# A fifth buffer for the exponentials, the value products three units behind, and VectorE's row maxima ahead of its low part

## The chip, the cores and the metric

One core of a Trainium2 chip runs the whole program. The metric is the device time of one execution in microseconds; three executions of the kernel before took 2961.27 to 2963.13 us, with a median of 2962.86 us. One more execution was profiled, and all rows below come from it: it took 2963.2 us, and the profile covers a span of 2961.4 us of these, so that 1.8 us lie around the span.

## What is computed

The reference is one block with two halves, on `x` of 2 batches, 2048 tokens and 512 columns. What the change touches is the first half, a causal attention with 16 heads of 32 columns, four heads sharing one key and value head:

```python
attn = jnp.einsum('bikgd,bjkd->bkgij', qg, k) * scale
attn = jnp.where(causal, attn, jnp.finfo(dt).min)
p = jax.nn.softmax(attn.astype(jnp.float32), axis=-1).astype(dt)
out = jnp.einsum('bkgij,bjkd->bikgd', p, v).reshape(b, t, H * D)
...
x = x + ga * attention(layernorm(x) * (1 + ca) + sa)
x = x + gb * ffn(layernorm(x) * (1 + cb) + sb)
```

The second half is a soft mixture of 16 experts; its code is the same before and after.

## The kernel before, in words

The program runs its two batches one after the other, each in four phases that end with a barrier of all engines (`end_phase`): normalise `x` and turn it; projections and attention; output projection and the two norms; the mixture.

**The attention of one batch** is a list of 320 units, 20 to a head (`UNITS`, `NU`, `UT`). A unit is two tiles of 128 keys against up to 512 queries, so that its scores are 1024 columns wide, or 896 and 384 where the diagonal cuts them. All engines walk through the same list in a fully unrolled loop, each in its own queue, held together by counting semaphores. For unit `u`:

- **TensorE** (`attend`, line 1616, and `scores`, `values`) does in step `u`: the scores of unit `u + 2` into one of two PSUM places (line 1588), which need the exponentials of unit `u` to have been read out (line 1582); then, for the head two ahead, two matmuls of raw scores for the row maxima (`score_rows`, line 1546), into a ring of three PSUM banks, where an item waits until VectorE has read the item three before it (`ring_free`, line 1569); then the value products of unit `u - LAG`, with `LAG = 2` (line 1610), which need the low part of that unit (lines 1602 and 1604).
- **ScalarE** (line 826) takes the exponential of unit `u` into float32 buffer `u % 4` of `p32`. It first waits for the scores and, at line 825, for the value products of unit `u - 4`, which read that buffer last; this is set up by an early increment of 4 on `pv_done` (line 1503).
- The exponential is used in two halves: `p_hi` is a view of the upper 16 bits of `p32`, and the **low part** `p32 - p_hi` is a subtraction of two SBUF operands into `p_lo`, made by GpSimd (line 674) or VectorE (line 1187). `ON_POOL` says by whom: in a head that still has maxima to prepare, VectorE has the units whose number ends in 2, 5 or 8, and GpSimd the rest; in the last two heads VectorE has three of five.
- **VectorE** does in step `u`: its low part, if the unit is one of its own, and then the two row maxima of the step (`take_maximum`, line 1165). In the steps 9 and 10 of heads 4, 8 and 12 it also splits a group's outputs (`split_outputs`, lines 1206 and 1209).
- **GpSimd** adds and scales a head's outputs (`normalise`, lines 659 and 662) seven steps after the head's last unit, ahead of that step's low part.

```python
for u in range(UT + LAG):                 # TensorE
    if u + 2 < UT: scores(u + 2)
    ...   # the row maxima's matmuls of step u
    if u >= LAG: values(u - LAG)
```

**The residual.** In the third phase GpSimd adds the attention's output, tile by tile, to `x_st`, a copy of the batch's `x` (line 691). SyncE loads `x_st` whole (line 480) before the attention begins, into memory that the turned `x` of the projections (`x_t`) held, and GpSimd waits for it once, on `ld_xr` (line 685).

Of the kernel before, what the change touches and what calls it, by code (L numbers as in the profile page):

```python
# [21 lines left out]
P = 128  # L22
# [11 lines left out]
NCH = T // 512  # L34
LAG = 2
QC = T // 4
# [126 lines left out]
def program(nc, x, wq, bq, wk, bk, wv, bv, wo, gamma, beta, mu, scale, w1, b1, w2, b2, cond, wmod, cos_tab, sin_tab, out):  # L163
# [5 lines left out]
    with keep:  # L169
# [3 lines left out]
        def sem(name):  # L173
# [94 lines left out]

        p_hi = p32[:, :, :].bitcast(BF16)[:, :, 1:4 * BANK:2]
        ctx.close()  # L270
# [46 lines left out]

        ld_c, ld_small, ld_wmod, ld_mu, ld_x, ld_w, ld_xr, ld_parts, st_parts = (
            sem(n) for n in ("ld_c", "ld_small", "ld_wmod", "ld_mu", "ld_x", "ld_w", "ld_xr", "ld_parts", "st_parts"))
        ld_b2, b2_clear, b2_split = sem("ld_b2"), sem("b2_clear"), sem("b2_split")  # L320
# [83 lines left out]
        def _(sp):  # L404
# [30 lines left out]
            with sp.Fori(0, B) as b:  # L435
# [43 lines left out]
                stack_chunk(*before)  # L479
                load(x_st, x[b].rearrange("(t p) d -> p t d", p=P), ld_xr)  # L480
                for g in range(HKV):
                    for h in range(G):
                        if g * G + h + AHEAD - 1 < H:
                            maxima_stored(g * G + h + AHEAD - 1)
                        if g + 2 < HKV:
# [6 lines left out]
                            settle(sp)  # L492
                end_phase(sp, b, 1)

                def fetch_mu(e):
# [85 lines left out]
        def _(pool):  # L581
# [44 lines left out]
            with pool.Fori(0, B) as b:  # L626
# [38 lines left out]
                def attend():  # L665
                    for u in range(UT):
                        for n, j in ended(u - 5 - LAG):
                            if j == 3:
                                normalise(n)
                        if ON_POOL[u]:  # L670

                            w = width(UNITS[u % NU][1])
                            pool.wait_ge(exp_done, b * UT + u + 3)
                            pool.tensor_tensor(p_lo[:, u % 4, 0:w], p32[:, u % 4, 0:w], p_hi[:, u % 4, 0:w],  # L674
                                               ALU.subtract).then_inc(lo_pool, 1)
                    normalise(H - 1)
# [7 lines left out]
                end_phase(pool, b, 1)  # L684
                pool.wait_ge(ld_xr, (b + 1) * 16)
                settle(pool)

                def residual(t):

                    pool.wait_ge(y_done, b * NT + t + 1)  # L690
                    pool.tensor_tensor(xf[:, t, :], y_st[:, t % 4, :], x_st[:, t, :], ALU.add).then_inc(x1_done, 1)
# [49 lines left out]
        def _(act):  # L741
# [26 lines left out]
            with act.Fori(0, B) as b:  # L768
# [41 lines left out]
                def evacuate(n, j):  # L810

                    act.wait_ge(pv_done, b * UT + n * NU + LAST[j] + 5)
                    if j == 0:
                        act.wait_ge(o_done, b * H + n + 1)
                    act.activation(o_un[n % 2][:, 4 * j:4 * j + 4, :], ps[:, 4, 0:4 * VW].rearrange("p (t n) -> p t n", t=4),
                                   ACT.Copy).then_inc(o_evac, 1)

                def attend():
                    for u in range(UT):
                        for n, j in ended(u - 2 - LAG):  # L820
                            evacuate(n, j)
                        w = width(UNITS[u % NU][1])
                        act.wait_ge(s_ps, b * UT + u + 1)

                        act.wait_ge(pv_done, b * UT + u + 1)
                        act.activation(p32[:, u % 4, 0:w], scores_of(u, w), ACT.Exp, scale=SM_SCALE).then_inc(exp_done, 1)  # L826
                        for kind, i in (ITEMS_AT[u - 1] if u else []):
                            if kind == "row":
                                maxima_row(i, RING_BANK[kind, i])
                            elif kind == "turn":  # L830
                                outputs_quarter(i // 4, i % 4, RING_BANK[kind, i])
                    evacuate(H - 1, 3)
# [166 lines left out]
        def _(dve):  # L999
# [100 lines left out]
            with dve.Fori(0, B) as b:  # L1100
# [76 lines left out]
                def attend():  # L1177
                    for u in range(UT):
                        for n, j in ended(u - 4 - LAG):
                            if j == 3:  # L1180
                                sums_inverse(n)
                        n, k = divmod(u, NU)
                        if not ON_POOL[u]:

                            w = width(UNITS[k][1])
                            dve.wait_ge(exp_done, b * UT + u + 3)
                            dve.tensor_tensor(p_lo[:, u % 4, 0:w], p32[:, u % 4, 0:w], p_hi[:, u % 4, 0:w],  # L1187
                                              ALU.subtract).then_inc(lo_dve, 1)
                        for kind, i in ITEMS_AT[u]:
                            if kind == "unit":  # L1190
                                take_maximum(i)
                        if n and n % G == 0 and k in SPLIT_STEPS:
# [266 lines left out]
        def _(pe):  # L1459
# [42 lines left out]

            pe.sem_inc(pv_done, 4)
            late_r, last_r = pe.alloc_register("late"), pe.alloc_register("last")
            with pe.Fori(0, B) as b:
# [88 lines left out]
                def values(u):  # L1594
# [11 lines left out]
                    for kt, q0 in tiles:  # L1606
                        for qt in range(q0 // P, 4):

                            for part in (p_hi, p_lo):
                                mm = pe.matmul(ps[:, 4, qt * VW:(qt + 1) * VW], part[:, u % 4, at:at + P], v_stack[:, g, kt, :],  # L1610
                                               start=(kt == 0 and qt == 0 and part is p_hi),
                                               stop=(kt == 4 * j + 3 and part is p_lo), skip_group_check=True)
                            at += P
# [234 lines left out]
```

## Time and profile before

| | |
|---|---|
| median of 3 executions | 2962.86 us |
| the profiled execution | 2963.2 us, span 2961.4 us |
| mean granted clock of TensorE | 0.917 of full speed |
| attention loop of the first batch, heads 0 to 13 | from 265 to 735 us of the span |
| the same, heads 14 and 15 | from 735 to 786 us |
| attention loop of the second batch, same two parts | from 1695 to 2165 and from 2165 to 2216 us |

The page of the profile gives each engine's busy time, and the chain of work that ended last. PE is TensorE's matmuls, PEld its weight loads, DVE VectorE, ACT ScalarE, POOL GpSimd, SP SyncE. In a row of the view of waits stand the waiting instruction, what released it, the sum in microseconds, the number of waits and the longest. In a row of the view of windows stand the stretch, its length, each engine's busy time with its count of instructions, the granted clock (1.00 is 2.4 GHz, 0.50 is 1.2 GHz), the share of the DMA engines and GB/s. A wait of TensorE is listed once for PE and once for PEld; the rows below are of PE.

### The profile page before, as it was taken

The numbers are of one execution on the slowest core, as the hardware profiler recorded it, in microseconds if no ns is written. First come the engines' busy times: TensorE is split into PE (matmuls) and PEld (weight loads), VectorE is DVE, ScalarE is ACT, GpSimd is POOL, SyncE is SP. The second block draws the span as 40 slices with busy tenths as digits, with TensorE's granted clock in tenths as the row PEclk, the third lists the DMA queues.
The fourth block names the chain that finished last, engine by engine and source line by source line (L and its number), as shares of the span: only waits on it lengthen the run. The fifth ranks groups of instructions, "written<-read, shape, count | busy, mean of one in ns | idle before, by whom it ended". The sixth has DMA issues, their size and how long they took to land.

```text
span 2961.4 us, 57985 instructions
## 1 busy us (share of the span) xinstructions
PE 2479.0 (84%) x20992; PEld 1420.2 (48%) x21016; DVE 1854.1 (63%) x2787; ACT 1278.8 (43%) x1834; POOL 1355.3 (46%) x896
## 2 busy tenths in 40 slices
PE   5688888888717999999956888888874499999998
PEld 3544555555403555554423455555551255555544
DVE  2658999998684333334535899999977633333363
ACT  1223665566435444442213165665562534444321
POOL 0246888887651000005633488878875200000375
PEclk9599999999857999999977999999997599999999
DMA  4322000000101222223442200000001012221343
GB/s 168 124 84 87 13 13 13 7 2 2 43 26 47 72 75 75 75 74 95 153 136 72 83 22 13 18 7 2 2 2 68 25 68 75 75 75 68 97 138 112
DMA packets 110845, 178.32 MB, mean 60 GB/s; under 512 B 15813, under 2 KB 61894, under 8 KB 108774
## 3 DMA queue, kind: packets, MB, share of 16 engines
q1 hardware_dynamic: 110278, 170.38, 17.5%
q8 instruction: 178, 2.92, 0.4%
q10 hardware_dynamic: 288, 4.19, 0.3%
q14 instruction: 101, 0.83, 0.1%
HBM read 109.39 MB, written 65.01 MB: 59 GB/s over the span
## 4 chain that ended last, share of the span: by engine, by line
PE 48%; POOL 25%; issue 16%; DVE 7%; ACT 2%; DMA 1%; DVEq 1%; POOLq 0%; SPq 0%; ACTq 0%
POOL p_lo L674 20%; PE ps L1704 12%; PE ps L1727 11%; PE ps L1768 4%; PE ps L1771 4%; PE ps L1769 4%; PE ps L1717 2%; PE ps L1537 2%; PE ps L1677 1%; PE ps L1475 1%; POOL xf L697 1%; PE ps L1745 1%; PE ps L1546 1%; DVE row_max L1165 1%; POOL cos L659 1%
## 5 line engine op out<-in xcount | busy, mean ns | idle before, releaser
L674 POOL TENSOR_TENSOR p_lo<-p 128x1024 f16<-128x1024 f32 (+2 forms) x424 | 777.1, 1855 | 172.9 <-ACT p L826 171.5
L826 ACT ACTIVATE p<-ps 128x1024 f32<-128x1024 f32 (+2 forms) x640 | 569.5, 895 | 334.6 <-PE ps L1610 331.4
L1165 DVE TENSOR_REDUCE row_max<-ps 128x1 f32<-128x512 f32 (+2 forms) x1120 | 609.8, 599 | 76.6 <-PE ps L1549 44.4
L734 POOL TENSOR_TENSOR o_th<-o_th,token_max 128x512 f32<-128x512 f32 x128 | 189.8, 1508 | 931.3 <-ACT token_max L971 838.1
L1546 PE MATMUL ps<-k_stack,q_stack 96*128 96x512 f16 (+3 forms) x1280 | 392.1, 358 | 88.7 <-DVE row_max L1165 68.1
L1610 PE MATMUL ps<-v_stack,p 128*128 128x65 f16 x4352 | 365.5, 197 | 48.1 <-POOL p_lo L674 46.9
L1588 PE MATMUL ps<-q_stack,k_stack 97*128 97x512 f16 (+3 forms) x1280 | 373.2, 362 | 35.6 <-ACT p L826 30.3
L1610 PEld LDWEIGHTS ps<-v_stack,p 128*128 128x128 bf16 x4352 | 316.5, 100 | 105.8 <-POOL p_lo L674 65.0
L1610 PE MATMUL ps<-v_stack,p_lo 128*128 128x65 f16 x4352 | 364.1, 197 | 0.0
L1704 PE MATMUL ps<-xn_th,mu_ring 128*128 128x512 f16 x1024 | 327.4, 388 | 11.7 <-ACT o_th L921 7.6
L1187 DVE TENSOR_TENSOR p_lo<-p 128x1024 f16<-128x1024 f32 (+1 forms) x216 | 313.7, 1457 | 29.5 <-ACT p L826 29.5
L1355 DVE TENSOR_REDUCE half_max<-l_st 128x1 f32<-128x1024 f32 x64 | 78.1, 1220 | 398.0 <-ACT l_st L916 398.0
L1727 PE MATMUL ps<-xln_h,o_tl 128*128 128x512 f16 x1024 | 320.2, 379 | 0.0
L1610 PEld LDWEIGHTS ps<-v_stack,p_lo 128*128 128x128 f16 x4352 | 302.9, 100 | 21.5 <-issue 3.9
L1546 PEld LDWEIGHTS ps<-k_stack,q_stack 96*128 96x128 f16 x1280 | 121.5, 99 | 268.6 <-DVE row_max L1165 152.2
L1425 DVE TENSOR_TENSOR o_tl<-o_th 128x512 f16<-128x512 f32 x128 | 160.6, 1267 | 93.6 <-ACT o_th L951 84.0
L1704 PE MATMUL ps<-xn_tl,mu_ring 128*128 128x512 f16 x512 | 198.1, 387 | 0.0
L1727 PE MATMUL ps<-xln_l,o_tl 128*128 128x512 f16 x512 | 194.0, 379 | 0.0
L1769 PE MATMUL ps<-so_l,o_th 128*128 128x512 f16 x512 | 194.0, 379 | 0.0
L1768 PE MATMUL ps<-so_h,o_th 128*128 128x512 f16 x512 | 193.7, 378 | 0.0
L1771 PE MATMUL ps<-so_h,o_tl 128*128 128x512 f16 x512 | 192.9, 377 | 0.0
L951 ACT ACTIVATE o_th<-o_th 128x512 f32<-128x512 f32 x128 | 79.0, 628 | 231.1 <-POOL o_th L734 231.1
(237 smaller groups left out, 4066.5 us busy)
## 6 DMA issues: line engine op xcount, KB each, us to landing
logits_scratch<-l_st SPq DMA_DIRECT2D x64, 512.0 KB, 4.2
o_th<-logits_scratch SPq DMA_DIRECT2D x128, 256.0 KB, 3.0
w_sb<-in_L_ffn_W_dram SPq DMA_DIRECT2D x64, 256.0 KB, 2.8
q_stack<-qk_scratch SPq DMA_DIRECT2D x96, 128.0 KB, 2.9
qk_scratch<-o_tl SPq DMA_DIRECT2D x40, 256.0 KB, 2.2
mu_ring<-mu_scratch SPq DMA_DIRECT2D x32, 256.0 KB, 5.0
x_scratch<-xf SPq DMA_DIRECT2D x32, 256.0 KB, 2.0
xn_th<-x_scratch SPq DMA_DIRECT2D x8, 1024.0 KB, 8.2
```

What stands on the lines that cost most here:

```text
L674: pool.tensor_tensor(p_lo[:, u % 4, 0:w], p32[:, u % 4, 0:w], p_hi[:, u % 4, 0:w], ALU.subtract).then_inc(lo_pool, 1)
L826: act.activation(p32[:, u % 4, 0:w], scores_of(u, w), ACT.Exp, scale=SM_SCALE).then_inc(exp_done, 1)
L1165: dve.reduce_max(row_max[:, (w // NA + AHEAD) % 2, i, p:p + 1], ps[:, RING_BANK["unit", w], 0:cols], AX.X).then_inc(a_max, 1)
L1187: dve.tensor_tensor(p_lo[:, u % 4, 0:w], p32[:, u % 4, 0:w], p_hi[:, u % 4, 0:w], ALU.subtract).then_inc(lo_dve, 1)
L1546: mm = pe.matmul(ps[:, bank, 0:w], q_stack[0:SROWS, g % 2, h, i * P:(i + 1) * P], k_stack[0:SROWS, g, p * BANK:p * BANK + w], start=True, ...
L1588: mm = pe.matmul(ps[:, bank, col:col + QC - q0], k_stack[:, g, kt * P:(kt + 1) * P], q_stack[:, g % 2, h, j * QC + q0:(j + 1) * QC], start ...
L1610: mm = pe.matmul(ps[:, 4, qt * VW:(qt + 1) * VW], part[:, u % 4, at:at + P], v_stack[:, g, kt, :], start=(kt == 0 and qt == 0 and part is ...
L1704: mm = pe.matmul(ps[:, q, :], mu_ring[:, t % 3, left, k, :], right[:, k, q * BANK:(q + 1) * BANK], start=(m == 0), stop=(m == 3 * KT - 1))
L1727: mm = pe.matmul(ps[:, 6, :], num_t[:, r, left, a, :], (xln_h, xln_l)[right][:, a, :], start=(a == 0 and left == right), stop=(a == NT - 1 ...
L1768: pe.matmul(ps[:, t % NB, :], c_hi[:, r, at], so_h[:, e, :], start=(e == 0), stop=False)
L1769: pe.matmul(ps[:, t % NB, :], c_hi[:, r, at], so_l[:, e, :], start=False, stop=False)
L1771: pe.matmul(ps[:, t % NB, :], c_lo[:, r, at], so_h[:, e, :], start=False, stop=(e == E - 1))
```

## The change

`LAG` becomes 3, a constant `UR = 5` counts the buffers of exponentials and low parts, and the buffer of unit `u` is `u % 5`. The first four lie where they lay; the fifth pair lies in the memory of `x_t`, which no engine reads any more by then. That memory is also the second half of `x_st`: so `x_st` is loaded in two halves, the first where the whole was loaded, the second after the attention's barrier, and GpSimd waits for each half ahead of its first tile. VectorE's low part moves behind the step's maxima. The early increment, and ScalarE's counts when it reads out the outputs, follow the constant. All that is tied to `LAG` moves by one step: the read-out of a head's outputs, the inverse of its sums, and `normalise`.

```diff
-LAG = 2
+LAG = 3
+UR = 5
...
-        p_hi = p32[:, :, :].bitcast(BF16)[:, :, 1:4 * BANK:2]
+        spare = x_t[:, :, :].rearrange("p k t -> p (k t)")[:, 5 * 2 * BANK:8 * 2 * BANK]
+        p32_r = [p32[:, r] for r in range(4)] + [spare[:, 0:4 * BANK].bitcast(F32)]
+        p_lo_r = [p_lo[:, r] for r in range(4)] + [spare[:, 4 * BANK:6 * BANK].bitcast(FP16)]
+        p_hi_r = [p.bitcast(BF16)[:, 1:4 * BANK:2] for p in p32_r]
...
+        ld_xr = [sem(f"ld_xr_{r}") for r in range(2)]
...
-                load(x_st, x[b].rearrange("(t p) d -> p t d", p=P), ld_xr)
+                load(x_st[:, 0:HT], x[b, 0:HT * P].rearrange("(t p) d -> p t d", p=P), ld_xr[0])
...
                 end_phase(sp, b, 1)
+                load(x_st[:, HT:NT], x[b, HT * P:T].rearrange("(t p) d -> p t d", p=P), ld_xr[1])
...
-                            pool.tensor_tensor(p_lo[:, u % 4, 0:w], p32[:, u % 4, 0:w], p_hi[:, u % 4, 0:w],
+                            pool.tensor_tensor(p_lo_r[u % UR][:, 0:w], p32_r[u % UR][:, 0:w], p_hi_r[u % UR][:, 0:w],
...
-                pool.wait_ge(ld_xr, (b + 1) * 16)
-                settle(pool)
                 def residual(t):
+                    if t % HT == 0:
+                        pool.wait_ge(ld_xr[t // HT], (b + 1) * 16)
+                        settle(pool)
...
-                    act.wait_ge(pv_done, b * UT + n * NU + LAST[j] + 5)
+                    act.wait_ge(pv_done, b * UT + n * NU + LAST[j] + UR + 1)
...
-                        act.activation(p32[:, u % 4, 0:w], scores_of(u, w), ACT.Exp, scale=SM_SCALE).then_inc(exp_done, 1)
+                        act.activation(p32_r[u % UR][:, 0:w], scores_of(u, w), ACT.Exp, scale=SM_SCALE).then_inc(exp_done, 1)
...
-                        if not ON_POOL[u]:
-                            w = width(UNITS[k][1])
-                            dve.wait_ge(exp_done, b * UT + u + 3)
-                            dve.tensor_tensor(p_lo[:, u % 4, 0:w], p32[:, u % 4, 0:w], p_hi[:, u % 4, 0:w],
-                                              ALU.subtract).then_inc(lo_dve, 1)
                         for kind, i in ITEMS_AT[u]:
                             if kind == "unit":
                                 take_maximum(i)
+                        if not ON_POOL[u]:
+                            w = width(UNITS[k][1])
+                            dve.wait_ge(exp_done, b * UT + u + 3)
+                            dve.tensor_tensor(p_lo_r[u % UR][:, 0:w], p32_r[u % UR][:, 0:w], p_hi_r[u % UR][:, 0:w],
+                                              ALU.subtract).then_inc(lo_dve, 1)
...
-            pe.sem_inc(pv_done, 4)
+            pe.sem_inc(pv_done, UR)
...
-                            for part in (p_hi, p_lo):
-                                mm = pe.matmul(ps[:, 4, qt * VW:(qt + 1) * VW], part[:, u % 4, at:at + P], v_stack[:, g, kt, :],
+                            for part in (p_hi_r[u % UR], p_lo_r[u % UR]):
+                                mm = pe.matmul(ps[:, 4, qt * VW:(qt + 1) * VW], part[:, at:at + P], v_stack[:, g, kt, :],
```

## Rows read from the trace of the kernel before

**Rows 1.** The page: busy time of the engines, and its chain by line.

```profile
PE 2479.0 (84%) x20992; PEld 1420.2 (48%) x21016; DVE 1854.1 (63%) x2787; ACT 1278.8 (43%) x1834; POOL 1355.3 (46%) x896
...
POOL p_lo L674 20%; PE ps L1704 12%; PE ps L1727 11%; PE ps L1768 4%; PE ps L1771 4%; PE ps L1769 4%; PE ps L1717 2%; PE ps L1537 2%; PE ps L1677 1%; PE ps L1475 1%; POOL xf L697 1%; PE ps L1745 1%; PE ps L1546 1%; DVE row_max L1165 1%; POOL cos L659 1%
```

**Rows 2.** Windows: the two parts of the attention loop, first and second batch.

```profile
265.00:735.00 470.00, 408.85 (x5531) 266.04 (x5532) 432.90 (x680) 281.44 (x370) 392.60 (x224) 0.96 0.05 14
735.00:786.00 51.00, 38.02 (x610) 26.81 (x606) 35.19 (x25) 32.00 (x41) 36.33 (x20) 0.91 0.01 2
1695.00:2165.00 470.00, 408.50 (x5525) 265.67 (x5526) 432.68 (x680) 281.76 (x370) 392.62 (x225) 0.96 0.05 14
```

**Rows 3.** Waits from 265 to 735 us, heads 0 to 13 of the first batch.

```profile
POOL p_lo L674 <- ACT p L826: 75.9, 58, 4.3
PE ps L1546 <- DVE row_max L1165: 34.1, 59, 2.0
DVE row_max L1165 <- PE ps L1549: 22.1, 24, 5.4
PE ps L1610 <- POOL p_lo L674: 16.1, 26, 0.8
DVE row_max L1165 <- PE ps L1546: 14.1, 23, 1.6
PE ps L1588 <- ACT p L826: 11.4, 34, 3.1
...
DVE p_lo L1187 <- ACT p L826: 0.6, 1, 0.6
```

**Rows 4.** Windows of single heads of the first batch.

```profile
296.40:328.90 32.50, 28.78 (x386) 18.55 (x385) 29.21 (x49) 19.01 (x25) 27.57 (x17) 0.95 0.05 14
328.90:360.10 31.20, 27.32 (x387) 17.80 (x386) 29.53 (x49) 19.02 (x25) 27.86 (x17) 1.00 0.05 15
...
391.30:429.60 38.30, 32.03 (x418) 20.96 (x417) 35.21 (x51) 22.20 (x29) 28.45 (x16) 0.91 0.05 12
429.60:462.40 32.80, 29.09 (x389) 18.91 (x388) 29.30 (x49) 19.39 (x26) 28.14 (x18) 0.95 0.05 14
...
524.60:562.90 38.30, 32.24 (x417) 20.90 (x416) 35.23 (x51) 22.23 (x29) 28.49 (x16) 0.91 0.01 2
...
658.20:698.00 39.80, 33.48 (x418) 22.02 (x417) 35.71 (x51) 22.15 (x29) 29.16 (x16) 0.87 0.01 2
698.00:729.30 31.30, 27.43 (x387) 17.87 (x386) 29.39 (x49) 19.43 (x26) 28.12 (x17) 1.00 0.01 2
```

**Rows 5.** Windows: a stretch at half clock inside a head.

```profile
445.60:449.00 3.40, 3.40 (x38) 2.40 (x37) 1.35 (x3) 0.49 (x1) 3.40 (x3) 0.50 0.02 5
```

**Rows 6.** Timeline of GpSimd and VectorE, low parts of one head, separately and together.

```profile
498.23 1.89 POOL L674 TENSOR_TENSOR p_lo<-p 128x1024 f16<-128x1024 f32 x1 [2.44 <-ACT p L826]
...
497.09 1.22 DVE L1187 TENSOR_TENSOR p_lo<-p 128x1024 f16<-128x1024 f32 x1
...
504.42 4.72 POOL L674 TENSOR_TENSOR p_lo<-p 128x1024 f16<-128x1024 f32 x2
...
505.31 2.08 DVE L1187 TENSOR_TENSOR p_lo<-p 128x1024 f16<-128x1024 f32 x1
```

**Rows 7.** Lines by form, VectorE from 265 to 735 us: the split of outputs.

```profile
L1209 DVE TENSOR_TENSOR w_h<-o_sb,w_h 128x2048 f16<-128x2048 f32 x2 | 5.4, 2696 | 0.0
L1206 DVE CAST w_h<-o_sb 128x2048 f16<-128x2048 f32 x2 | 5.3, 2633 | 0.0
```

**Rows 8.** Waits of TensorE from 735 to 786 us, heads 14 and 15.

```profile
PE ps L1610 <- POOL p_lo L674: 7.3, 4, 3.5
```

**Rows 9.** The load of 2 MB; SyncE's first issue and GpSimd's ninth residual.

```profile
xn_tl<-in_L_attn_x_dram SPq DMA_DIRECT2D x2, 2048.0 KB, 8.1
...
795.01 0.84 SPq L406 DMA_DIRECT2D mu_ring<-mu_scratch  x2
...
811.56 1.15 POOL L691 TENSOR_TENSOR xf<-xn_th,xn_tl 128x512 f32<-128x512 f32 x1 [0.57 <-DVE xn_th L1239]
```

More of the change, by code:

```diff
@@ L314, in program @@
         ctx.close()
-        ld_c, ld_small, ld_wmod, ld_mu, ld_x, ld_w, ld_xr, ld_parts, st_parts = (
-            sem(n) for n in ("ld_c", "ld_small", "ld_wmod", "ld_mu", "ld_x", "ld_w", "ld_xr", "ld_parts", "st_parts"))
+        ld_c, ld_small, ld_wmod, ld_mu, ld_x, ld_w, ld_parts, st_parts = (
+            sem(n) for n in ("ld_c", "ld_small", "ld_wmod", "ld_mu", "ld_x", "ld_w", "ld_parts", "st_parts"))
+        ld_xr = [sem(f"ld_xr_{r}") for r in range(2)]
         ld_b2, b2_clear, b2_split = sem("ld_b2"), sem("b2_clear"), sem("b2_split")
@@ L1182, in attend @@
                         n, k = divmod(u, NU)
+                        for kind, i in ITEMS_AT[u]:
+                            if kind == "unit":
+                                take_maximum(i)
                         if not ON_POOL[u]:
@@ L1186, in attend @@
                             dve.wait_ge(exp_done, b * UT + u + 3)
-                            dve.tensor_tensor(p_lo[:, u % 4, 0:w], p32[:, u % 4, 0:w], p_hi[:, u % 4, 0:w],
+                            dve.tensor_tensor(p_lo_r[u % UR][:, 0:w], p32_r[u % UR][:, 0:w], p_hi_r[u % UR][:, 0:w],
                                               ALU.subtract).then_inc(lo_dve, 1)
-                        for kind, i in ITEMS_AT[u]:
-                            if kind == "unit":
-                                take_maximum(i)
                         if n and n % G == 0 and k in SPLIT_STEPS:
@@ L1607, in values @@
                         for qt in range(q0 // P, 4):
-                            for part in (p_hi, p_lo):
-                                mm = pe.matmul(ps[:, 4, qt * VW:(qt + 1) * VW], part[:, u % 4, at:at + P], v_stack[:, g, kt, :],
-                                               start=(kt == 0 and qt == 0 and part is p_hi),
-                                               stop=(kt == 4 * j + 3 and part is p_lo), skip_group_check=True)
+                            for part in (p_hi_r[u % UR], p_lo_r[u % UR]):
+                                mm = pe.matmul(ps[:, 4, qt * VW:(qt + 1) * VW], part[:, at:at + P], v_stack[:, g, kt, :],
+                                               start=(kt == 0 and qt == 0 and part is p_hi_r[u % UR]),
+                                               stop=(kt == 4 * j + 3 and part is p_lo_r[u % UR]), skip_group_check=True)
                             at += P
```

## The prediction, made before the changed kernel was run

> **What bounds the kernel now.** I read the page first: TensorE is busy 84% of the span, GpSimd 46%, yet the chain that ended last gives its largest share, 20%, to GpSimd's low parts, line 674 [rows 1]. That is work of the attention loop alone, so the loop is the place to look. The windows over it [rows 2] show 470.0 us for heads 0 to 13 and 51.0 us for heads 14 and 15, with VectorE busy for 432.9 of the 470.0, TensorE 408.85 and GpSimd 392.6; the second batch repeats the first (432.68 of 470.00). So all numbers below are worked out for one batch and doubled. VectorE has 37.1 us free, TensorE 61.2.
>
> Next the waits of these 470 us [rows 3]. TensorE's free time has three causes: VectorE's row maxima, which hold a PSUM bank (34.1), GpSimd's low parts (16.1 in 26 waits, none over 0.8), ScalarE's exponentials (11.4). VectorE's has one: it waits for row-max matmuls (22.1 + 14.1). GpSimd waits for exponentials for 75.9. So TensorE and VectorE hold each other up through a ring of three banks, and what GpSimd adds makes TensorE late with the next row-max matmuls.
>
> Then the heads one by one [rows 4]. Seven of the fourteen take 31.1 to 31.5 us (first and last shown: 31.2 and 31.3), at full clock. Three take 32.5 to 32.8 (two shown) at a mean granted clock of 0.95: after waits of TensorE the clock fell to 0.50, that is 1.2 GHz, for 3.4 us, in which TensorE is busy all the time and VectorE only 1.35 us [rows 5]. Three, in which VectorE splits a group's outputs, take 38.3, 38.3 and 39.8. The first starts the pipeline.
>
> A plain head leaves little: of 31.2 us VectorE is busy for 29.53, which leaves 1.67, and GpSimd for 27.86, which leaves 3.34 [rows 4]. And the two stand in each other's way [rows 6]. A VectorE low part of 1024 columns takes 1.22 us where GpSimd is idle, and 2.08 where it starts inside a GpSimd low part; a GpSimd one takes 1.89 alone, and two in a row with that VectorE one among them take 4.72, 0.94 more than twice 1.89. So they take turns, at 0.86 us to the one and 0.94 to the other.
>
> **The change, part by part.**
>
> *Values three units behind, with a fifth buffer.* In step u TensorE now needs the low part of unit u - 3. The exponential of unit u waits for the values of u - 5, done in step u - 2, just as those of u - 4 are now. So exponentials start where they do now against TensorE's steps, and only the way from exponential to values gains a step. A step is 31.2 / 20 = 1.56 us; the longest wait of TensorE for GpSimd is 0.8. I take all 16.1 us of these waits as gone. What of that reaches the end is another matter, since VectorE is next:
>
> - Plain heads: at most 1.67 us each, VectorE's free time; at least nothing, where the engine pair only takes turns later. GpSimd has 3.34 free, but VectorE's low part of 1.22 runs in it [rows 6]; 2.1 are left. I take 0.3, near the low end, as both engines sit within 1.7 to 2.1 us of full: 7 x 0.3 = 2.1.
> - Half-clock heads: 32.5 and 32.8 against 31.2 is 1.3 to 1.6. The waits for GpSimd that come before the fall go, so I take 1.4 each: 3 x 1.4 = 4.2; bounds 0 and 1.4 + 1.67.
> - Split heads: the split is 2.633 + 2.696 = 5.3 us on VectorE [rows 7]; 38.3 - 31.2 - 5.3 = 1.8, and 39.8 gives 3.3, together 6.9. TensorE is held there by VectorE's own work, which stays, so I take a third, 2.3; bounds 0 and 6.9.
> - Heads 14 and 15: no maxima, and TensorE waits 7.3 us for GpSimd in four waits, the longest 3.5 [rows 8]. A step is 51 / 40 = 1.3 us; I take one off each of the two long ones: 2.6; bounds 0 and four steps, 5.2.
>
> *VectorE's low part last.* The order becomes: maxima of u, low part of u, maxima of u + 1. That is the cycle there was, with the low part one unit older. In heads 0 to 13 the second row-max matmul of step u needs the first maximum of step u - 1 read, and VectorE does that after the low part of u - 2; so the values of u - 3 never wait for VectorE. What it buys is that the low part can't wait for its exponential, and that was 0.6 us [rows 3]. I cost it at nothing. What it may cost is under the slower rival: low parts that ran while GpSimd waited may now meet it.
>
> *Steps that move along.* ScalarE's read-out, the inverse and GpSimd's two additions of a head come one step later, each behind the same values as now: nothing. At the end of the loop three products instead of two are left, but the last low part sets that end: nothing, at most a step of 1.3 us.
>
> *The split load.* The first half of the residual's input stays where it was. The second is issued by SyncE after the barrier, at about 795 us, ahead of the loads of the mixture (their two issues took 0.84 us together, so one costs about 0.4 and is covered, as the mixture starts a phase later). All of it, 2 MB, took 8.1 us to land; even so it is there at 803.5, and GpSimd's ninth residual, the first to need it, starts at 811.56 [rows 9]. Cover of 8 us: nothing. Without it, the shifts, statistics and stores queued behind that residual would slip by up to 8.1 us.
>
> **Sum:** 2.1 + 4.2 + 2.3 + 2.6 = 11.2 us a batch, 22.4 in all; 2963.2 - 22.4 = 2940.8, rounded 2941. The profiled execution is 0.3 us above the median, which I let stand.
>
> The Trainium skill, page "SBUF — State Buffer", section "Who interferes with whom", says that a VectorE instruction with two SBUF inputs and a GpSimd instruction that reads SBUF share a port pair, and that the later one fully blocks until the first ends. The trace agrees: 2.08 and 4.72 us against 1.22 and 1.89 alone [rows 6]. By this rule the pair is as good as full in a plain head, its 2.1 us don't come, and the sum would be 2945.
>
> **Rivals.**
>
> 1. *More slack lets the engines run full.* For it: waits for GpSimd come before VectorE's own, so a removed stall could free all its idle time. Against it: 34.1 us of TensorE's waits are VectorE's, and two engines that take turns rarely run full. Upper bounds: 7 x 1.67 + 3 x 3.07 + 6.9 + 5.2 = 33 a batch, 66 in all: 2897. A likely case is two thirds of it, 2919.
> 2. *The pair takes turns and nothing else.* Low parts of the two engines must alternate whatever their deadlines, and what TensorE no longer waits for GpSimd it waits for VectorE's maxima. For it: rows 6, and that GpSimd's 75.9 us of waiting remain. Against it: the half-clock stretches, which cost wherever TensorE's waits crowd. Then only some 3 us of heads 14 and 15 come: 2960.
> 3. *Slower: the low part at the end of the step meets GpSimd.* Now VectorE starts one at 497.09 us, while GpSimd waits 2.44 us for the next exponential; it ends at 498.31 and GpSimd starts at 498.23 [rows 6]. Behind two maxima it would begin about when GpSimd is released. A collision costs 0.86 to 0.94 us; one more in each of 14 heads is 13 us a batch, 26 in all. With the half-clock heads kept, -8.4: 2981; with heads 14 and 15 better too, 2976. It decides once GpSimd falls more than a step of 1.56 us behind; against it, that slack is what the change adds.
>
> That the change doesn't do what it says can nearly be ruled out: the three places that count buffers, the early increment, line 825 and the read-out, all move together.
>
> **How the numbers follow.** My forecast has 0.45, between 2925 and 2955; rival 1 has 0.2, rival 2 has 0.14, rival 3 has 0.21. Within 0.2% (about 6 us, what a measurement of this kernel can tell from no change) lies rival 2. So faster 0.65, same 0.14, slower 0.21. The range takes in most of rival 1 and the lower end of rival 3: 2905 to 2977; its own range for the forecast alone is 2925 to 2955.
>
> **What would show it.** Right: TensorE's waits for GpSimd in heads 0 to 13 fall from 16.1 us to under 3; plain heads stay near 31; the half clock leaves the heads without a split; VectorE's waits for row-max matmuls fall from 36 to about 25. Right for the load: the ninth residual waits for nothing from a DMA. Wrong towards rival 1: plain heads below 30.3. Wrong towards rival 3: the mean of line 1187's 1024-wide low part grows by 0.5 us or more, and plain heads exceed 31.5. If TensorE still waits for GpSimd as before, the step of slack was eaten up by GpSimd itself, and the first part is wrong.

## The result, and the profile after

| | before | after |
|---|---|---|
| median | 2962.99 us of 4 executions (2961.27 to 2963.42) | 3058.43 us of 4 (3058.24 to 3058.57) |
| the profiled execution, its span | 2963.2 us, 2961.4 us | 3058.49 us, 3056.7 us |
| heads 0 to 13 of the first batch | 261.2 to 731.0 us | 260.7 to 777.3 us |
| heads 14 and 15, to the first residual | 731.0 to 797.9 us | 777.3 to 845.3 us |

The heads are told apart here by VectorE's reduction of `neg_max`, the last thing that it does in each of them: heads 0 to 13 of a batch lie between the second and the sixteenth of these reductions in it. The windows below are cut at rounder places, as in [rows 2].

The ratio is 1.0324, with a 95% interval from 1.0307 to 1.034: slower by 95 us, on the other side of the 2941 that I predicted and outside the range up to 2977. The mean granted clock fell only from 0.917 to 0.915.

The page after, its busy times and its chain by line, against [rows 1]. Line numbers have moved: the low part is L680 on GpSimd and L1197 on VectorE, the row maximum L1172, the matmuls for it L1553, the scores L1595, the values L1617, the exponential L833.

```profile
PE 2492.3 (82%) x20992; PEld 1432.1 (47%) x21016; DVE 1955.4 (64%) x2787; ACT 1281.5 (42%) x1834; POOL 1393.0 (46%) x896
...
PE ps L1711 11%; PE ps L1734 11%; DVE row_max L1172 7%; PE ps L1775 4%; PE ps L1778 4%; PE ps L1553 4%; PE ps L1776 4%; POOL p_lo L680 4%; PE ps L1595 3%; PE ps L1617 3%; PE ps L1724 2%; DVE p_lo L1197 1%; PE ps L1544 1%; PE ps L1684 1%; PO
```

In the chain GpSimd's low parts fell from 20% to 4%, and VectorE's row maxima rose from 1% to 7%: in it GpSimd has given way to VectorE. VectorE has the same 2787 instructions and is busy for 101.3 us more. The span grew by 95.3. The windows of the kernel after, first and second batch, then heads 14 and 15, then one plain head (columns as in [rows 2]):

```profile
265.00:785.00 520.00, 416.44 (x5576) 273.45 (x5577) 484.70 (x683) 285.32 (x374) 413.19 (x226) 0.95 0.04 11
1740.00:2260.00 520.00, 412.22 (x5535) 270.72 (x5534) 482.55 (x680) 285.13 (x373) 413.99 (x227) 0.95 0.04 11
785.00:833.00 48.00, 36.24 (x562) 25.16 (x559) 34.18 (x22) 28.89 (x38) 35.94 (x19) 0.86 0.01 2
...
518.75:553.99 35.24, 27.12 (x392) 18.02 (x388) 34.08 (x49) 19.07 (x25) 28.98 (x17) 1.00 0.05 13
```

Nearly all of the loss lies in heads 0 to 13: they take 516.5 us where they took 469.8, 46.7 more, and in the second batch 46.9. Heads 14 and 15, up to the first residual, take 1.2 us more in the first batch. In a window 50 us longer VectorE's busy time has grown by 51.8 (484.70 against 432.90 in [rows 2]). A plain head takes 35.2 us at full clock, where it took 31.2 [rows 4], and VectorE is busy for 34.08 of them. The lines of the low parts in the first of these windows, one form each:

```profile
L1197 DVE TENSOR_TENSOR p_lo<-p 128x1024 f16<-128x1024 f32 x58 | 133.8, 2307 | 0.4 <-ACT p L833 0.4
...
L1197 DVE TENSOR_TENSOR p_lo<-p 128x384 f16<-128x384 f32 x15 | 22.5, 1498 | 0.0
L1197 DVE TENSOR_TENSOR p_lo<-p 128x896 f16<-128x896 f32 x15 | 17.0, 1131 | 0.0
...
L680 POOL TENSOR_TENSOR p_lo<-p 128x1024 f16<-128x1024 f32 x86 | 175.7, 2048 | 70.8 <-ACT p L833 70.8
L680 POOL TENSOR_TENSOR x_t<-x_t 128x1024 f16<-128x1024 f32 x28 | 76.1, 2719 | 4.0 <-ACT x_t L833 4.0
...
L680 POOL TENSOR_TENSOR x_t<-x_t 128x384 f16<-128x384 f32 x14 | 11.6, 828 | 10.2 <-ACT x_t L833 10.2
```

VectorE's 1024-wide low part takes 2307 ns in the mean, where it took 1589 before. The fifth buffer, which the trace names `x_t` after the memory it lies in, isn't slow memory: GpSimd's 384-wide low part takes 828 ns there. Its 1024-wide ones take 2719, longer than the 2048 of the others; that is GpSimd waiting for VectorE, for in e1 below, with the same buffer, they take 2021 against 2039. The waits of the same stretch, against [rows 3]:

```profile
PE ps L1553 <- DVE row_max L1172: 92.6, 82, 2.0
PE ps L1595 <- ACT p L833: 11.1, 22, 3.1
PE ps L1617 <- POOL p_lo L680: 0.8, 1, 0.8
...
DVE row_max L1172 <- PE ps L1553: 27.0, 48, 1.6
DVE row_max L1172 <- PE ps L1556: 6.3, 2, 5.5
...
POOL p_lo L680 <- ACT p L833: 84.2, 67, 2.9
```

The step of slack did what it was meant to: TensorE's waits for GpSimd are 0.8 us where they were 16.1. But its waits for VectorE's maxima went from 34.1 to 92.6, and GpSimd isn't late: it waits for exponentials longer than before (84.2 against 75.9).

**One low part, seen closely.** The start of a plain head after, with VectorE, GpSimd and ScalarE. The units are the third, fourth and fifth of the head, numbers 2, 3 and 4; VectorE has number 2, GpSimd 3 and 4.

```profile
521.29 0.89 DVE L1172 TENSOR_REDUCE row_max<-ps 128x1 f32<-128x512 f32 x2 [0.52 <-PE ps L1553]
522.09 2.68 DVE L1197 TENSOR_TENSOR p_lo<-p 128x1024 f16<-128x1024 f32 x1
...
521.80 1.90 POOL L680 TENSOR_TENSOR p_lo<-p 128x1024 f16<-128x1024 f32 x1 [2.05 <-ACT p L833]
523.65 2.66 POOL L680 TENSOR_TENSOR x_t<-x_t 128x896 f16<-128x896 f32 x1
...
519.01 1.03 ACT L833 ACTIVATE p<-ps 128x1024 f32<-128x1024 f32 x1 [1.35 <-PE ps L1617]
...
520.72 1.00 ACT L833 ACTIVATE p<-ps 128x1024 f32<-128x1024 f32 x1
```

The exponential of unit 2 ends at 520.04 and that of unit 3 at 521.72. Between the two GpSimd has nothing to do. VectorE could have made unit 2's low part there, but it takes the step's maxima first and comes to it at 522.09, 0.29 us after the second exponential released GpSimd. So it waits for nearly the whole of GpSimd's instruction, and ends 1.07 us after that one (524.77 against 523.70). GpSimd's next, begun at 523.65, waits in its turn: 2.66 us, where the same width in the same buffer took 1.68 in the kernel e1 below.

### The profile page after: what moved, and what is told of

It reads as the page before. It is cut to its first block, busy times and chain, and to the rows that moved or that the text cites. A ratio compares the mean times of both kernels' runs of the same rounds, so it can differ in the third digit from the quotient of the medians.

```text
span 3056.7 us, 57993 instructions
## 1 busy us (share of the span) xinstructions
PE 2492.3 (82%) x20992; PEld 1432.1 (47%) x21016; DVE 1955.4 (64%) x2787; ACT 1281.5 (42%) x1834; POOL 1393.0 (46%) x896
## 4 chain that ended last, share of the span: by engine, by line
PE 55%; issue 17%; DVE 14%; POOL 8%; ACT 2%; DVEq 1%; DMA 1%; POOLq 0%; SPq 0%; ACTq 0%
PE ps L1711 11%; PE ps L1734 11%; DVE row_max L1172 7%; PE ps L1775 4%; PE ps L1778 4%; PE ps L1553 4%; PE ps L1776 4%; POOL p_lo L680 4%; PE ps L1595 3%; PE ps L1617 3%; PE ps L1724 2%; DVE p_lo L1197 1%; PE ps L1544 1%; PE ps L1684 1%; POOL xf L704 1%
## 5 line engine op out<-in xcount | busy, mean ns | idle before, releaser
L680 POOL TENSOR_TENSOR p_lo<-p 128x1024 f16<-128x1024 f32 (+2 forms) x312 | 574.7, 1855 | 189.7 <-ACT p L833 189.6
L1172 DVE TENSOR_REDUCE row_max<-ps 128x1 f32<-128x512 f32 (+2 forms) x1120 | 613.4, 599 | 72.6 <-PE ps L1553 53.2
L833 ACT ACTIVATE p<-ps 128x1024 f32<-128x1024 f32 (+2 forms) x512 | 460.4, 902 | 258.1 <-PE ps L1617 254.4
L1553 PE MATMUL ps<-k_stack,q_stack 96*128 96x512 f16 (+3 forms) x1280 | 389.5, 362 | 203.5 <-DVE row_max L1172 186.7
L1595 PE MATMUL ps<-q_stack,k_stack 97*128 97x512 f16 (+3 forms) x1280 | 382.6, 370 | 34.4 <-ACT p L833 25.7
L1197 DVE TENSOR_TENSOR p_lo<-p 128x1024 f16<-128x1024 f32 (+1 forms) x200 | 387.7, 1941 | 11.1 <-ACT p L833 11.0
L1617 PE MATMUL ps<-v_stack,p 128*128 128x65 f16 x3520 | 297.9, 198 | 16.0 <-POOL p_lo L680 15.3
L1617 PE MATMUL ps<-v_stack,p_lo 128*128 128x65 f16 x3520 | 297.1, 198 | 0.0
L1553 PEld LDWEIGHTS ps<-k_stack,q_stack 96*128 96x128 f16 x1280 | 120.1, 100 | 368.6 <-DVE row_max L1172 258.4
L1617 PEld LDWEIGHTS ps<-v_stack,p 128*128 128x128 bf16 x3520 | 262.0, 101 | 62.6 <-POOL p_lo L680 20.4
L680 POOL TENSOR_TENSOR x_t<-x_t 128x896 f16<-128x896 f32 (+1 forms) x112 | 248.0, 2214 | 28.5 <-ACT x_t L833 28.5
L1617 PEld LDWEIGHTS ps<-v_stack,p_lo 128*128 128x128 f16 x3520 | 248.3, 101 | 20.1 <-issue 3.1
```

The source lines that it names most:

```text
L680: pool.tensor_tensor(p_lo_r[u % UR][:, 0:w], p32_r[u % UR][:, 0:w], p_hi_r[u % UR][:, 0:w], ALU.subtract).then_inc(lo_pool, 1)
L833: act.activation(p32_r[u % UR][:, 0:w], scores_of(u, w), ACT.Exp, scale=SM_SCALE).then_inc(exp_done, 1)
L1172: dve.reduce_max(row_max[:, (w // NA + AHEAD) % 2, i, p:p + 1], ps[:, RING_BANK["unit", w], 0:cols], AX.X).then_inc(a_max, 1)
L1197: dve.tensor_tensor(p_lo_r[u % UR][:, 0:w], p32_r[u % UR][:, 0:w], p_hi_r[u % UR][:, 0:w], ALU.subtract).then_inc(lo_dve, 1)
L1553: mm = pe.matmul(ps[:, bank, 0:w], q_stack[0:SROWS, g % 2, h, i * P:(i + 1) * P], k_stack[0:SROWS, g, p * BANK:p * BANK + w], start=True, ...
L1595: mm = pe.matmul(ps[:, bank, col:col + QC - q0], k_stack[:, g, kt * P:(kt + 1) * P], q_stack[:, g % 2, h, j * QC + q0:(j + 1) * QC], start ...
```

## The experiments

The kernel before took 2960.78 to 2962.11 us in the median beside each group of these, so the medians stand side by side. Theory A: the order costs it all, through VectorE and GpSimd waiting for each other. Rivals: the depth or the fifth buffer (B), or the order in some other way than through the pair of engines (C). Sums of VectorE's low parts below are over the 84 units of heads 0 to 13 of the first batch; before it is 118.8 us, after 168.2.

| | kernel | median us | ratio to before, 95% |
|---|---|---|---|
| e1 | depth and buffer, low part first | 2939.95 | 0.993, 0.9908 to 0.9951 |
| e2 | kernel before, low part last | 3043.66 | 1.028, 1.0259 to 1.0301 |
| e3 | after, VectorE without a pair | 2875.03 | 0.9714, 0.9691 to 0.9737 |
| e4 | before, VectorE without a pair | 2873.17 | 0.97, 0.9682 to 0.9717 |
| e5 | after, GpSimd yields | 2992.76 | 1.0104, 1.0087 to 1.0121 |
| e6 | e1, GpSimd yields | 2957.41 | 0.9984, 0.9975 to 0.9994 |
| e7 | after, low part between the maxima | 3053.5 | 1.0287, 1.0255 to 1.032 |
| e8 | after, low part last for two of six | 3021.16 | 1.0194, 1.0176 to 1.0211 |
| e9 | before with the fifth buffer alone | 3003.62 | 1.0138, 1.0117 to 1.016 |
| e10 | e1 with six buffers | 2949.92 | 0.9958, 0.9944 to 0.9971 |

### The two halves of the change alone: e1 and e2

e1 is the kernel after with this block of VectorE's loop back ahead of the maxima; e2 is the kernel before with it behind them.

```diff
+                        if not ON_POOL[u]:
+                            ...
                         for kind, i in ITEMS_AT[u]:
                             if kind == "unit":
                                 take_maximum(i)
-                        if not ON_POOL[u]:
-                            ...
```

> The changed kernel with VectorE's low part back ahead of the step's maxima; the fifth buffer and the values three units behind stay. Theory A (the order alone costs: a low part behind the maxima starts just after GpSimd has begun one, and waits for nearly all of it): plain heads at 29.8 to 31.2 us instead of 35.2, the mean of VectorE's 1024-wide low part near 1.6 us instead of 2.3, and 2925 to 2965 us in all, so at or below the kernel before. Theory B (the depth costs: the fifth buffer, or the later values, drive GpSimd and VectorE into each other): it stays at 3030 to 3065 us.

> The kernel before with nothing changed but VectorE's low part behind the step's maxima (four buffers, values two units behind). Theory A: the loss comes all the same, 3040 to 3090 us, and the mean of VectorE's 1024-wide low part is 2.1 us or more; a little slower than the changed kernel, as the values have a step less of slack. Theory B: 2955 to 2990 us.

Theory A gave the right range for both. Against the kernel before that ran beside them (2960.78), the depth alone is faster by 21 us, and the order alone slower by 83. With the depth in place the order costs 118 us (2939.95 to 3058.43). So B falls as a cause of the loss by itself. But the two don't add up: with the low part last, the depth gains nothing and costs another 15 us (3043.66 to 3058.43), where I had expected e2 to be the slower one; why wasn't settled. Plain heads of e1 take 31.4 us, just above the 31.2 that I expected. e1 beats both kernels, and nothing below is faster among those that compute all of it. Its windows of heads 0 to 13, of a plain head, one with a split and one that ran at half clock in part before; its waits; its low parts; and on the timeline VectorE's, GpSimd's and ScalarE's rows for the same three units as above:

```profile
265.00:726.00 461.00, 398.34 (x5515) 262.44 (x5516) 426.80 (x680) 282.42 (x370) 400.33 (x225) 0.98 0.04 13
...
329.87:361.29 31.42, 27.20 (x391) 17.84 (x388) 29.62 (x49) 19.05 (x25) 28.23 (x17) 1.00 0.05 15
392.70:429.29 36.59, 32.41 (x416) 21.19 (x413) 32.54 (x50) 22.57 (x29) 29.19 (x16) 0.91 0.05 13
429.29:460.95 31.66, 27.45 (x399) 18.08 (x396) 29.61 (x49) 19.05 (x25) 28.91 (x18) 1.00 0.05 14
```

```profile
PE ps L1553 <- DVE row_max L1172: 46.0, 56, 2.2
PE ps L1595 <- ACT p L833: 10.0, 21, 3.1
PE ps L1617 <- POOL p_lo L680: 4.9, 12, 0.4
```

```profile
L1194 DVE TENSOR_TENSOR p_lo<-p 128x1024 f16<-128x1024 f32 x57 | 88.6, 1554 | 0.0
```

```profile
494.47 1.21 DVE L1194 TENSOR_TENSOR p_lo<-p 128x1024 f16<-128x1024 f32 x1
...
495.59 1.89 POOL L680 TENSOR_TENSOR p_lo<-p 128x1024 f16<-128x1024 f32 x1 [2.48 <-ACT p L833]
497.44 1.68 POOL L680 TENSOR_TENSOR x_t<-x_t 128x896 f16<-128x896 f32 x1
...
492.80 1.02 ACT L833 ACTIVATE p<-ps 128x1024 f32<-128x1024 f32 x1 [0.72 <-PE ps L1617]
...
494.50 1.00 ACT L833 ACTIVATE p<-ps 128x1024 f32<-128x1024 f32 x1
```

Here VectorE's low part runs from 494.47 to 495.68, in the gap in which GpSimd waits for the next exponential (it ends at 495.50), and nobody waits. It began 1.12 us ahead of GpSimd's; in the kernel after it began 0.29 behind.

### The pair taken out: e3 and e4

In both, VectorE's low part is left out; it reads the same exponentials with one input instead, and GpSimd clears the low parts' buffers once a batch.

```diff
-                            dve.tensor_tensor(p_lo_r[u % UR][:, 0:w], p32_r[u % UR][:, 0:w], p_hi_r[u % UR][:, 0:w],
-                                              ALU.subtract).then_inc(lo_dve, 1)
+                            dve.reduce_max(row_dummy[:, u:u + 1], p32_r[u % UR][:, 0:w], AX.X).then_inc(lo_dve, 1)
```

> The changed kernel with VectorE's low part replaced by a row maximum over the same exponentials, one SBUF input, about 1.2 us for 1024 columns, so that it takes no turns with GpSimd; the low parts of these units are left out (GpSimd also clears the low-part buffers once a batch, a few us). Theory A says that all of the loss is VectorE waiting for GpSimd: then this kernel is at or below the one with the same replacement in the kernel before, within 15 us, and both are at 2900 to 2950 us. Theory C (the order costs through the ring of three banks, whatever the low part meets): it stays 40 us or more above its twin.

> The kernel before with the same replacement: VectorE's low part is a row maximum over the exponentials, and the low parts of these units are left out. Theory A: 2900 to 2950 us, since the 0.38 us that a 1024-wide low part now waits for GpSimd goes; within 15 us of its twin or above it. Theory C: 2900 to 2950 us as well, but 40 us or more below its twin.

The 1024-wide instruction in its place, in e3 and then in e4:

```profile
L1199 DVE TENSOR_REDUCE row_dummy<-p 128x1 f32<-128x1024 f32 x56 | 67.7, 1209 | 0.0
```

```profile
L1189 DVE TENSOR_REDUCE row_dummy<-p 128x1 f32<-128x1024 f32 x57 | 68.9, 1209 | 0.9 <-ACT p L828 0.9
```

It takes the 1.21 us of a low part that meets nobody, each time. With it, the kernels before and after are the same to 2 us, and their plain heads take 29.0 us in both. So C, which wanted 40 us or more between them, falls as the main cause: the 95 us come from the two engines waiting for each other. One limit remains: the twins differ in depth too, so a cost of the order by itself could hide behind a gain of the depth. By an estimate that is at most some 19 us, as TensorE waits 9.6 us a batch for GpSimd in e4. Both times lie 25 us and more below the 2900 to 2950 that I expected: taking the pair out is worth 88 us in the kernel before. Some of that came by the clock, whose mean rose from 0.917 to 0.927. The Trainium skill, page "SBUF — State Buffer", section "Who interferes with whom", says that a VectorE instruction with one SBUF input, outside its 2-port modes, doesn't contend with GpSimd, and that the order of issue decides which of two contending instructions blocks. Both agree with the rows here: 1209 ns against 2307 with two inputs, and 1.21 us against 2.68 for the same unit begun ahead of GpSimd's or behind.

### GpSimd yields: e5 and e6

e5 is the kernel after, e6 is e1, each with a wait that makes GpSimd start a unit behind one of VectorE's only when that is done.

```diff
+                            if 0 < u < (H - AHEAD) * NU and not ON_POOL[u - 1]:
+                                pool.wait_ge(lo_dve, dve_units(b, u - 1) + 1)
```

> The changed kernel, but in heads 0 to 13 GpSimd begins a unit's low part only when VectorE has finished its own of the unit just before. Theory A1 (the price is set by who begins first: VectorE comes 0.1 to 0.5 us behind GpSimd and waits for the rest of a 1.89 us low part): VectorE's 1024-wide low parts take 1.2 to 1.3 us instead of 2.3, GpSimd has the room to wait, plain heads fall to 31 to 33 us, and the whole to 2930 to 2985 us. Theory A2 (the pair has no room, whoever begins first): GpSimd then waits as long, TensorE waits for GpSimd's low parts again, and it stays above 3010 us.

> The kernel with the low part first and values three units behind, with the same rule for GpSimd. There VectorE's low parts wait 25 us in all per batch, in heads 0 to 13. Theory A1: that wait goes, plain heads fall from 31.4 to 30 to 31.2 us, and the whole to 2905 to 2938 us. Theory A2: GpSimd loses what VectorE wins, 2935 to 2960 us.

e5 came out between the two: 66 of the 95 us are back, not all. Its waits of GpSimd and of TensorE, and its low part, heads 0 to 13:

```profile
POOL p_lo L682 <- DVE p_lo L1199: 94.1, 56, 4.8
POOL x_t L682 <- DVE p_lo L1199: 19.9, 15, 2.4
...
PE ps L1619 <- POOL p_lo L682: 23.1, 13, 1.8
```

```profile
L1199 DVE TENSOR_TENSOR p_lo<-p 128x1024 f16<-128x1024 f32 x56 | 78.1, 1395 | 0.0
```

VectorE's low parts have lost most of their waiting (their sum is 109.9 us), but the gap that GpSimd gives up is still lost: it waits 114 us for VectorE, and TensorE waits for GpSimd again. Behind the maxima, then, somebody loses the gap; the wait only moves it to the engine that can bear it better. With the low part first (e6) the same wait costs 17 us against e1, as A2 had it.

### Where in the step, and how many: e7 and e8

e8 leaves the low part of the kernel after last only for the units whose number ends in 2, and puts the others first (first diff); e7 puts it between the step's two maxima (second diff).

```diff
-                        if not ON_POOL[u]:
+                        if not ON_POOL[u] and u % 10 == 2:
```

```diff
+                        units = [i for kind, i in ITEMS_AT[u] if kind == "unit"]
+                        for i in units[:1]:
+                            take_maximum(i)
                         if not ON_POOL[u]:
                             ...
+                        for i in units[1:]:
+                            take_maximum(i)
```

> The changed kernel with VectorE's low part between the two maxima of the step, so about 0.7 us earlier than in the changed kernel and 0.7 us later than with the low part first. If the collision is a matter of when VectorE begins against ScalarE's next exponential, which releases GpSimd, this falls between the two: 2960 to 3030 us, with the mean 1024-wide low part between 1.7 and 2.2 us. If any place behind a maximum costs the same: 3045 to 3065 us.

> The low part behind the maxima only for the units whose number ends in 2, two of VectorE's six in a head; first for the others, values three units behind. In the changed kernel these two take 1.3 and 0.5 us longer than before, 50 us over 28 heads. If what is lost is VectorE's waiting added up: 2965 to 3010 us. If one collision in a head is swallowed by free time: 2935 to 2955 us.

In its total e7 is as slow as behind both maxima, but its heads are of two kinds. The windows of heads 1 and 3 of its first batch, both without a split:

```profile
302.96:340.55 37.59, 30.90 (x389) 19.34 (x386) 35.42 (x48) 19.05 (x25) 29.12 (x18) 0.91 0.04 12
...
378.10:410.90 32.80, 28.15 (x390) 17.80 (x387) 30.84 (x49) 19.07 (x25) 28.98 (x16) 1.00 0.05 14
```

At full clock a head takes 32.8 us, between the 31.4 of e1 and the 35.2 of the kernel after, and VectorE's low parts take 9.7 us of it (8.6 in e1, 13.0 after). At a clock of 0.91 it takes 37.6, with 14.2 us of low parts. So the place between the maxima costs 1.4 us a head at full clock, and "any place behind a maximum costs the same" isn't what these heads show; the rest goes with the lower clock. Whether the late low parts bring the clock down or follow it, no run here separates.

e8 missed: I expected the waits of two units to add up to 2965 to 3010, and it took 3021. Its windows of heads 0 to 13, and its low parts that stayed last and that came first:

```profile
265.00:763.00 498.00, 421.25 (x5461) 277.19 (x5461) 451.12 (x676) 278.55 (x363) 399.61 (x222) 0.91 0.04 11
```

```profile
L1203 DVE TENSOR_TENSOR p_lo<-p 128x1024 f16<-128x1024 f32 x28 | 62.4, 2228 | 0.0
L1194 DVE TENSOR_TENSOR p_lo<-p 128x1024 f16<-128x1024 f32 x28 | 51.2, 1830 | 0.0
```

The 1024-wide low parts that came first, those of units 8 and 15, are slower too: 1830 ns, where the same two take 1.62 us in e1. And the granted clock is 0.91, against 0.98 in e1. Only two heads of e8, both in its second batch, ran at full clock; they take 33.0 and 33.1 us. By an estimate, 28 heads at 1.6 us more than e1's would give some 2985, inside the range; what lies above it goes with the clock, which I had left out.

### The buffers: e9 and e10

e9 is e1 with `LAG = 2`, the fifth buffer alone. e10 is e1 with `UR = 6`, its sixth pair in the other part of `x_t`, so that both halves of the residual's input are loaded after the barrier.

```diff
-LAG = 3
+LAG = 2
```

> The fifth buffer alone: low part first, values two units behind as before, so that the exponential of unit u waits for the values of u - 5, done in step u - 3, and may begin as soon as its scores are there. It splits what the kernel with the low part first gained over the one before (21 us): if the later values made the gain, this stays at 2950 to 2968 us, as TensorE still waits for GpSimd's low parts (16 us a batch in heads 0 to 13); if the buffer's room made it, 2925 to 2945 us, as GpSimd is then fed earlier and its waits for exponentials (75.9 us) fall.

```diff
-UR = 5
+UR = 6
...
-                load(x_st[:, 0:HT], x[b, 0:HT * P].rearrange("(t p) d -> p t d", p=P), ld_xr[0])
...
                 end_phase(sp, b, 1)
+                load(x_st[:, 0:HT], x[b, 0:HT * P].rearrange("(t p) d -> p t d", p=P), ld_xr[0])
```

> Low part first, values three units behind, and a sixth buffer beside the fifth, so that exponentials begin as soon as their scores are there; the residual's input is then loaded whole after the barrier, in two halves, and its first tile may wait 2 to 6 us a batch for it. If earlier exponentials feed GpSimd without new collisions: plain heads at 30 to 31 us instead of 31.4, 2915 to 2935 us. If they release GpSimd while VectorE's low part runs, or earlier than it: the mean 1024-wide low part grows above 1.8 us, and it is at 2945 to 3010 us.

e9 missed both ranges: a buffer more, and 42 us slower. Its windows of heads 0 to 13, of heads 2 and 10 of the first batch and head 2 of the second, all without a split, and its waits:

```profile
265.00:746.00 481.00, 418.37 (x5484) 271.97 (x5485) 433.08 (x678) 273.01 (x364) 394.06 (x224) 0.92 0.04 12
...
330.46:361.62 31.16, 26.97 (x392) 17.59 (x389) 29.49 (x48) 18.64 (x26) 28.54 (x17) 1.00 0.05 15
605.88:640.33 34.45, 30.04 (x391) 19.28 (x388) 30.50 (x48) 18.77 (x26) 27.35 (x16) 0.90 0.01 2
1780.50:1814.60 34.10, 29.86 (x391) 19.30 (x388) 30.19 (x48) 18.62 (x26) 27.98 (x17) 0.90 0.04 14
```

```profile
PE ps L1617 <- POOL p_lo L680: 21.3, 26, 0.9
```

The low parts hardly wait longer than before (their sum is 121.5 us against 118.8). What changed is the clock: 0.92 over 481 us, against 0.96 over 470 in [rows 2]. As the levels are 1.00 and 0.50, that is 0.16 x 481 = 77 us at 1.2 GHz against 0.08 x 470 = 38. The same head 2 shows the price: at full clock in the first batch it takes 31.2 us, as in the kernel before, and at 0.90 in the second 34.1. That is 2.9 us for 0.20 x 34.1 = 6.8 us at 1.2 GHz, about 0.4 us for each. 39 us more at that level make 16, and heads 0 to 13 slipped by 14.6 (484.4 us against 469.8). So at full clock the buffer costs such a head nothing, and the loss goes with the clock. What goes with such a clock isn't the same in every kernel: in e7 it is 4.8 us a head, and in the kernel after next to nothing (head 3 takes 35.4 us at 0.90, a head at full clock 35.2). Why TensorE drops to 1.2 GHz so much oftener with one buffer more wasn't settled: its waits for GpSimd are more (21.3 against 16.1), but not by much.

e10 is 10 us slower than e1; the spans of the profiled executions differ by 8.3, and heads 0 to 13 of the two batches take 3.7 and 4.6 us longer, at a clock of 0.97 against 0.98 in the first. So it lies in the second range, but not for its reason: the mean 1024-wide low part is 1.58 us, not above 1.8. The load, whose cover is gone, delays the first residual. GpSimd's first residuals of e10:

```profile
792.38 4.58 POOL L698 TENSOR_TENSOR xf<-xn_th,xn_tl 128x512 f32<-128x512 f32 x4 [12.82 <-DVE xn_th L1246]
797.53 1.16 POOL L698 TENSOR_TENSOR xf<-xn_th,xn_tl 128x512 f32<-128x512 f32 x1 [0.57 <-DVE xn_th L1246]
```

Four run back to back, while VectorE's outputs come at a spacing of 1.73 us: the first was held up by something else, and its load, issued from 786.41 on and 5.8 us on its way, is the only other thing that it waits for. By the ninth residual that is made up: it starts 80.15 us after the end of head 13, in e1 80.56. In the second batch it starts 82.34 us after, in e1 80.35, so there up to 2 us may be the load's.

## Why the prediction was wrong

**The failing step** is "VectorE's low part last", which I costed at nothing. It costs 118 us with the depth in place, 83 without. My argument was that the cycle of maxima and low part stays the same, with the low part one unit older. That is so for TensorE, whose values have the slack, and I checked only who waits for the low part. What I should have asked is what GpSimd does at the moment at which it starts. Ahead of the maxima it starts in the gap in which GpSimd waits for its next exponential; behind them it starts just after that exponential has come.

**The slower rival named the mechanism, and its price and its condition were wrong.** I had one more collision a head, at 0.86 to 0.94 us. Measured: the 84 low parts of heads 0 to 13 grew from 118.8 to 168.2 us, 3.5 us a head, and the loop slipped by 46.7 (469.8 to 516.5). VectorE's 49.4 us more are more than that whole slip; it had 1.67 us free in a plain head. There were two errors.

- *The size of one.* I took 0.86 from the only collision that I looked at [rows 6], where VectorE began in the middle of GpSimd's instruction. A low part waits for what is left of that instruction: at 522.09 nearly all was left, and it cost 2.68 - 1.21 = 1.47 us.
- *The number.* Of the six low parts of a head, those of units 2, 5 and 15 grew from 1.21, 0.77 and 1.50 us to 2.53, 1.57 and 2.56 in the mean (1.3, 0.8 and 1.1 more), that of unit 12 by 0.5, and the other two stayed or shrank. The order repeats in each head, so what goes wrong in one goes wrong in all.

"Decides once GpSimd falls more than a step behind" was wrong as well: GpSimd is early, not late, and waits 84.2 us for exponentials.

**Values three units behind, with a fifth buffer.** e1 holds this part alone, and its median of 2939.95 is within 1 us of my sum; but that is luck, as errors of the terms cancelled. Heads 0 to 13 gained 9.7 us in the first batch (469.8 to 460.1), where I had 8.6. The three half-clock heads gave 3.4, where I had 4.2. The split heads gave 7.6, where I had 2.3 and an upper bound of 6.9: 36.6, 36.0 and 36.1 us. Plain heads lost 1.8 in sum, where I had a gain of 2.1: they take 31.4 to 31.7. Head 0 gave 0.6. Heads 14 and 15 gave nothing: from their start to the first residual e1 takes 66.86 us, the kernel before 66.89; I had 2.6. By an estimate, most of what came is the clock: 0.98 over 461 us against 0.96 over 470 is 18 us at 1.2 GHz against 38, at the 0.4 us each of e9 some 8 us. (Two digits of the clock make each of these sums uncertain by 5 us.) The waits for GpSimd that I took as gone fell to 0.8 in the kernel after, to 4.9 in e1. By the rule of the Trainium skill that I weighed (page "SBUF — State Buffer", section "Who interferes with whom") the plain heads gain nothing and the sum is 2945; in that term the trace of e1 agrees, with 31.42 us against 31.2.

**What would show it.** Right: the waits of TensorE for GpSimd under 3 us. Wrong: plain heads near 31; the half clock leaving heads without a split, where in the first batch heads 3, 5, 9, 10 and 13 still have 0.90 to 0.95 (in e1 it left all of them but head 0); VectorE's waits for matmuls, 33.3 us where I wrote 25. The sign that I had written for the slower rival, a 1024-wide low part 0.5 us longer and plain heads over 31.5, is what came: 0.7 and 35.2.

**The split load** costs nothing, as predicted. GpSimd's eighth and ninth residual of the kernel after, against [rows 9]:

```profile
857.48 1.16 POOL L698 TENSOR_TENSOR xf<-xn_th,xn_tl 128x512 f32<-128x512 f32 x1 [0.57 <-DVE xn_th L1246]
859.20 1.16 POOL L698 TENSOR_TENSOR xf<-xn_th,xn_tl 128x512 f32<-128x512 f32 x1 [0.57 <-DVE xn_th L1246]
```

The ninth, first to need the second half, follows in the rhythm of the others and waits for VectorE.

## What to carry to other kernels

When two engines take turns at something, moving one engine's work inside its step is not free because nobody waits for its result: ask what the other engine is doing when it starts, and which event releases that one. Here a start 1.12 us ahead of the other engine's cost nothing, and one 0.29 us behind it cost 1.47 us, most of the other's instruction; in an unrolled loop that comes back in every head. Try the parts of such a change alone: here the deeper pipeline was worth 21 us with the low part first, and the reordering that came with it hid that. Look at the granted clock of single heads as well, before a loss is put down to an order or a buffer.

## What the runs showed that I had not expected

- The pair of engines, with what hangs on it, was worth 88 us of the kernel before, 3%: with VectorE's instruction reading one input instead of two, the kernels before and after take 2873 and 2875 us.
- A buffer more, with nothing else changed, made the kernel 42 us slower, at a granted clock of 0.898 against 0.917 for the whole span.
- A VectorE low part of 384 columns takes 0.54 us alone and 1.50 us in the mean of the kernel after. So it loses 0.96 us to GpSimd, nearly as much as one of 1024 columns (1.10).
